# Three moves in a two-layer transformer kernel: the first layer's feed-forward steps reordered, the second attention's weights and roots moved, second-batch jobs placed among the opening chunks

**Trace summary.** How to read it: one execution, slowest core, us unless ns; L and a number is a source line. 1 busy time by engine, 2 the same in 40 slices (tenths; PEclk the granted TensorE clock), 3 DMA queues, 4 the chain that set the end, 5 groups by cost and what they waited for, 6 DMA issues and landing times. The chain is left out here.

```text
span 2847.7 us, 38702 instructions
## 1 busy us (share of the span) xinstructions
PE 2633.2 (92%) x14106; PEld 1258.1 (44%) x14106; DVE 1857.3 (65%) x3962; ACT 1268.9 (45%) x1936; POOL 850.1 (30%) x820
## 2 busy tenths in 40 slices
PE   4887999999999999788799998899999999899998
PEld 2443233333333332344465664344455454465665
DVE  6556988887877887366465334877767677366334
ACT  3332366656656667634221231255555555521221
POOL 2655032241331400166432441212111110153441
PEclk8897799999999999999899999799999999999999
DMA  3004312303303210000411663632334340301565
GB/s 122 1 1 99 51 36 39 62 18 56 60 20 51 43 26 2 1 1 1 141 34 39 146 156 97 122 55 54 57 63 63 62 68 2 111 17 50 124 161 156
DMA packets 162592, 175.76 MB, mean 62 GB/s; under 512 B 19090, under 2 KB 135762, under 8 KB 162258
## 3 DMA queue, kind: packets, MB, share of 16 engines
q1 hardware_dynamic: 146948, 152.57, 24.4%
q0 software_dynamic: 12416, 17.84, 3.8%
q10 hardware_dynamic: 3040, 2.88, 0.4%
HBM read 116.32 MB, written 56.13 MB: 61 GB/s over the span
## 5 line engine op out<-in xcount | busy, mean ns | idle before, releaser
L1853 DVE TENSOR_REDUCE a_mx<-a_bank 128x1 f32<-128x512 f32 (+3 forms) x1792 | 1035.6, 627 | 260.9 <-PE a_bank L1587 180.3
L1723 ACT ACTIVATE a_E<-a_bank 128x1024 f32<-128x1024 f32 (+3 forms) x896 | 796.0, 931 | 457.8 <-PE a_bank L1644 311.6
L1587 PE MATMUL a_bank<-a_KT,a_QT 96*128 96x512 bf16 (+4 forms) x1792 | 592.4, 376 | 26.6 <-DVE a_mx L1853 17.0
L1644 PE MATMUL a_bank<-a_QT,a_KT 99*128 99x512 bf16 (+4 forms) x1792 | 506.9, 358 | 4.2 <-DMA a_QT<-a_mT 2.3
L1659 PE MATMUL a_bank<-a_E,a_Vg 128*32 128x512 f32 (+3 forms) x3584 | 437.3, 560 | 0.7 <-ACT a_E L1723 0.7
L1587 PEld LDWEIGHTS a_bank<-a_KT,a_QT 96*128 96x128 bf16 (+1 forms) x1792 | 151.8, 98 | 516.5 <-DVE a_mx L1853 326.0
L1644 PEld LDWEIGHTS a_bank<-a_QT,a_KT 99*128 99x128 bf16 (+1 forms) x1792 | 170.3, 98 | 173.8 <-ACT a_E L1723 30.9
L1020 ACT ACTIVATE d_silu<-d_bank 128x512 f32<-128x512 f32 x96 | 57.2, 596 | 351.3 <-PE d_bank L894 345.6
L447 POOL TENSOR_TENSOR f_hl<-f_hT,f_hh 128x512 f16<-128x512 f32 x96 | 110.6, 1156 | 336.8 <-ACT f_hh L464 336.3
L1101 DVE SCALAR_TENSOR_TENSOR d_silu<-d_silu,d_bank 128x512 f32<-128x512 f32 x96 | 65.8, 685 | 202.7 <-ACT d_silu L1020 202.6
L909 PE MATMUL d_bank<-wdT,d_hT 128*128 128x256 f32 (+1 forms) x768 | 194.0, 396 | 4.2 <-DVE d_hT L1104 4.2
(11 more groups left out here) (243 smaller groups left out, 3775.6 us busy)
## 6 DMA issues: line engine op xcount, KB each, us to landing
parts<-a_parts SPq DMA_DIRECT2D x64, 384.0 KB, 2.6
a_QT<-parts SPq DMA_DIRECT2D x180, 128.0 KB, 5.7
a_KT<-parts SPq DMA_DIRECT2D x180, 128.0 KB, 8.9
d_wgu<-in_L_ffn_w_gate SPq DMA_DIRECT2D x64, 176.0 KB
d_wgu<-in_L_ffn_w_up SPq DMA_DIRECT2D x64, 176.0 KB
d_wd<-in_L_ffn_w_down SPq DMA_DIRECT2D x64, 176.0 KB
normalised<-d_xn SPq DMA_DIRECT2D x8, 1152.0 KB, 4.7
acc<-d_zero SPq DMA_DIRECT2D x2, 4224.0 KB, 15.8
```

The lines of the kernel that those rows point to most:

```text
L1587: last = nc.tensor.matmul(out[:, 0:w], QT[0:W, h, qt * P:(qt + 1) * P], KT[0:W, h, kh * HALF:kh * HALF + w], start=True, stop=not diag)
L1644: last = nc.tensor.matmul(out, KT[:, h, kt * P:(kt + 1) * P], QT[:, h, half * HALF + c0:(half + 1) * HALF], start=True, stop=not diag)
L1723: nc.scalar.activation(E[:, u % 2, 2 * pair:2 * pair + 2, c0:HALF], bank[:, 2 * pair:2 * pair + 2, c0:HALF], ACT.Exp).then_inc(exps, 1)
L1853: nc.vector.tensor_reduce(mx[:, x[1] // C % 2, j, qt, kh:kh + 1], out[:, 0:w], AX.X, ALU.max).then_inc(freed_dve, 1)
```

**Old kernel.**

| What | Before |
|---|---|
| time, median of 3 runs | 2836.43 us |
| profiled execution, its own time | 2849.46 us |
| its span | 2847.7 us |
| TensorE busy | 2633.2 us (92%) |
| VectorE busy | 1857.3 us (65%) |
| ScalarE busy | 1268.9 us (45%) |
| GpSimd busy | 850.1 us (30%) |
| mean granted clock of TensorE | 0.957 |
| transposed tokens kept, first feed-forward (first) to second call (last) | 41.9 to 1327.3 us |
| second call of the feed-forward, first transpose to last product | 1185.89 to 1364 us |

**Reference program.**

```
x = x + 0.5 * ffn0(layernorm(x))     # silu(h @ Wg.T) * (h @ Wu.T) @ Wd.T, hidden width 704, weights from integers
x = x + attention0(layernorm(x))     # 16 heads of 16, rotary turns, no mask
x = x + 0.5 * ffn0(layernorm(x))
x = x + 0.5 * moe(layernorm(x))      # rms norm, router, top 4 of 32 experts (width 176), plus a shared
                                     # expert of width 704 with its own gate; ends with inp + out
x = x + attention1(layernorm(x))     # 16 heads of 16, causal mask, a linear position bias per head
x = x + 0.5 * moe(layernorm(x))
```

```
att = softmax(q @ k.T * HD ** -0.5 + bias, axis=-1)
y = att @ v
out = y @ wo        # wo.T in the first layer
```

**Change tried.** It has five parts. In the feed-forward of the first layer all tiles are normalised by VectorE, where GpSimd did it for six of eight chunks, and VectorE's steps have a new order. There, and in the shared expert, the gate product has a semaphore of its own, so that ScalarE's tanh is released before the up product. The second attention's weights are loaded during the first mixture, into memory held since the start of the second layer. In the attention's opening, four tokens jobs, four value jobs and 3 (first attention) or 6 (second) projections of the second batch stand among the chunks, and the opening's jobs go through eight PSUM banks where it was three. In the second attention, ScalarE takes the root of the other batches' variances after the first batch's value jobs. Semaphores are cleared once more, between the first attention and the second feed-forward. GpSimd's clearing of the value tile waits until the first batch is normalised.

```diff
--- before.py
+++ after.py
@@ -139,6 +139,8 @@
         self.wuT = ctx.enter_context(self.nc.sbuf_tensor("wuT", [P, KC, FM], F32))
         self.wtT = ctx.enter_context(self.nc.sbuf_tensor("wtT", [P, KC, P], F32))
         self.wdT = ctx.enter_context(self.nc.sbuf_tensor("wdT", [P, FB, D], F32))
+        self.wqkvT = ctx.enter_context(self.nc.sbuf_tensor("wqkvT2", [P, KC, 3 * D], F32))
+        self.woT = ctx.enter_context(self.nc.sbuf_tensor("woT2", [P, KC, D], F32))
 
     def clear_semaphores(self):
 
@@ -392,7 +394,7 @@
                             for part in (xh, xl):
                                 last = nc.tensor.matmul(acc[:, j % 2, :], w[:, k, cols], part[:, s, k, :],
                                                         start=(k == 0 and part is xh), stop=(k == KC - 1 and part is xl))
-                    last.then_inc(gu_ready, 1)
+                        last.then_inc(gate_ready if acc is gate else up_ready, 1)
 
                 def down_proj(c, i):
                     if i == 0:
@@ -424,24 +426,10 @@
                     pool.wait_ge(out_s, START + t + 1)
                     nc.gpsimd.tensor_tensor(core.x[:, t, :], out[:, i % 2, :], core.x[:, t, :], ALU.add).then_inc(x_done, 1)
 
-                def normalise(c, i):
-                    t = c * CT + i
-                    if i == 0:
-                        pool.wait_ge(meaned, START + c * 3 + 2)
-                        nc.gpsimd.tensor_scalar(mean[:], mean[:], 1.0 / D, None, ALU.mult).then_inc(meaned, 1)
-                        pool.wait_ge(turned, START + c * CT)
-                        pool.wait_ge(meaned, START + (c + 1) * 3)
-                    nc.gpsimd.tensor_scalar(xn[:, i, :], core.x[:, t, :], mean[:, i:i + 1],
-                                            core.rstd[:, t:t + 1], ALU.subtract, ALU.mult).then_inc(normed, 1)
-
-                pool.wait_ge(normed, START + 2 * CT)
                 for c in range(NCH):
                     for j in range(FB):
                         if c and 1 <= j <= CT:
                             add(c - 1, j - 1)
-                        if j >= 4 and c + 2 < NCH:
-                            for i in (2 * j - 8, 2 * j - 7):
-                                normalise(c + 2, i)
                         r = hid(j)
                         pool.wait_ge(hh_ready, START + c * FB + j + 1)
                         nc.gpsimd.tensor_tensor(hl[0:r, c % 2, j, :], hT[0:r, j % 2, :], hh[0:r, c % 2, j, :], ALU.subtract).then_inc(hl_ready, 1)
...
@@ -522,6 +510,8 @@
                 def hidden(c, j):
                     n, r = c * FB + j, hid(j)
                     dve.wait_ge(silu2_s, START + n + 1)
+                    if j < FB - 1:
+                        dve.wait_ge(up_ready, START + c * (FB - 1) + j + 1)
                     if n > 1:
                         dve.wait_ge(hl_ready, START + n - 1)
                     nc.vector.scalar_tensor_tensor(out=hT[0:r, j % 2, :], in0=silu2[0:r, j % 2, :], scalar=core.hscale[0:r, j, 1:2],
@@ -564,28 +554,27 @@
                     more = c + 2 < NCH
                     for j in range(FB):
                         gated(c, j)
-                        if more and 1 <= j <= 2:
-                            mean_step(c + 2, j - 1)
-                        if j == 0 and c > 1:
-                            statistics((c - 1) * CT - 1)
-                            for t in range((c - 2) * CT, (c - 1) * CT):
-                                aggregate(t)
-                        if j >= 3 and c:
-                            statistics((c - 1) * CT + j - 3)
+                        if more and j <= 1:
+                            mean_step(c + 2, j)
+                        if j >= 2 and c:
+                            statistics((c - 1) * CT + j - 2)
                         hidden(c, j)
+                        if more and j == 1:
+                            mean_step(c + 2, 2)
+                        if more and j >= 2:
+                            normalise(c + 2, j - 2)
                         if c and 1 <= j <= CT:
                             residual(c - 1, j - 1)
                         if j == 3 and c + 1 < NCH:
                             lower_part(c + 1, 0)
                             lower_part(c + 1, 1)
-                residual(NCH - 1, 0)
-                statistics((NCH - 1) * CT - 1)
-                residual(NCH - 1, 1)
-                for t in range((NCH - 2) * CT, (NCH - 1) * CT):
-                    aggregate(t)
-                for i in range(2, CT):
+                    if c:
+                        for t in range((c - 1) * CT, c * CT):
+                            aggregate(t)
+                for i in range(CT):
                     residual(NCH - 1, i)
-                    statistics((NCH - 1) * CT + i - 2)
+                    if i > 1:
+                        statistics((NCH - 1) * CT + i - 2)
                 for i in (2, 3):
                     statistics((NCH - 1) * CT + i)
                 for t in range((NCH - 1) * CT, NT):
...
@@ -753,8 +742,13 @@
                     weights(e)
                 for r in range(NS):
                     send_xn(r)
+                if load:
+                    sp.dma_start(core.wqkvT[:], dram["L1_attn_W_qkv"].rearrange("(k p) e -> p k e", p=P)).then_inc(w_in, 16)
+                    sp.dma_start(core.woT[:], dram["L1_attn_W_o"].rearrange("(k p) e -> p k e", p=P)).then_inc(w_in, 16)
                 for e in range(DEEP, NE):
                     weights(e)
+                if load:
+                    sp.wait_ge(w_in, START + 128)
                 sp.wait_ge(added, 16 * NE)
                 for q in range(ROWS):
                     fetch(q)
@@ -808,7 +802,7 @@
                     last.then_inc(marked, 1)
 
                 pool.wait_ge(normed, START + RT)
-                pool.wait_ge(scales, START + 5)
+                pool.wait_ge(scales, START + 8)
                 for i in range(RT):
                     normalise(1, i)
                 for r in range(NS):
@@ -893,7 +887,7 @@
                         for k in range(KC):
                             last = nc.tensor.matmul(out, w[:, k, cols], xT[:, k, c * CW:(c + 1) * CW],
                                                     start=(k == 0), stop=(k == KC - 1))
-                    last.then_inc(gu_ready, 1)
+                        last.then_inc(up_ready if w is core.wuT else gate_ready, 1)
 
                 def down_proj(c, i):
 
...
@@ -1324,7 +1320,22 @@
 
     ahead_of_rows = ([("tokens", 0, n) for n in range(4)] + [("proj", 0, n) for n in range(NJ)]
                      + [("value", 0, n) for n in range(4)])
-    opening = ahead_of_rows + some(0, C + 3) + [("turn_m", 0)] + some(C + 3, C + AHEAD)
+    between = {}
+    for k in range(4):
+        between[(16 + 4 * k) if second else (44 + 4 * k)] = ("tokens", 1, k)
+        between[(31 + 4 * k) if second else (62 + 4 * k)] = ("value", 1, k)
+    EARLY = 6 if second else 3
+    for n in range(EARLY):
+        between[(33 + 4 * n) if second else (59 + 8 * n)] = ("proj", 1, n)
+    chunks_ahead = []
+    for n, x in enumerate(some(0, C + AHEAD)):
+        if n == C + 3:
+            chunks_ahead.append(("turn_m", 0))
+        chunks_ahead.append(x)
+        if n in between:
+            chunks_ahead.append(between[n])
+    opening = ahead_of_rows + chunks_ahead
+    WIDE = len(opening) - 2 * SB
     closing = [("turn_y", BG - 1, 1)] + [(kind, B - 1, n) for kind, n in
                (("turn_o", 2), ("turn_o", 3), ("out", 2), ("out", 3))]
 
@@ -1343,10 +1354,11 @@
                                    (8, "turn_o", 3), (9, "out", 2), (10, "out", 3)):
                     beside[G, u].insert(0, (kind, b - 1, k))
             if b + 1 < B:
-                for k in range(4):
-                    beside[G, 2 * k].append(("tokens", b + 1, k))
-                    beside[unit_of("value", b + 1, k)].append(("value", b + 1, k))
-                for n in range(NJ):
+                if b:
+                    for k in range(4):
+                        beside[G, 2 * k].append(("tokens", b + 1, k))
+                        beside[unit_of("value", b + 1, k)].append(("value", b + 1, k))
+                for n in range(0 if b else EARLY, NJ):
                     beside[unit_of("proj", b + 1, n)].append(("proj", b + 1, n))
         if G:
             beside[G, y_late].insert(0, ("turn_y", G - 1, 1))
@@ -1362,7 +1374,7 @@
     n_act = list(itertools.accumulate(x[0] in by_act for x in order))
     banks, earlier, holder = {}, {}, {}
     for n, x in enumerate(order):
-        own = n % 5 if n < len(ahead_of_rows) else 5 + (n - len(ahead_of_rows)) % SB
+        own = n % 5 if n < len(ahead_of_rows) else (n - len(ahead_of_rows) + 5) % 8 if n < WIDE else 5 + (n - WIDE) % SB
         banks[x], earlier[x], holder[own] = own, holder.get(own), x
 
     def freed_at(x):
...
@@ -1501,7 +1508,7 @@
                 for b in range(1, B):
                     for n in range(NJ):
```

(53 more changed lines are left out.)

**Estimate beforehand.** TensorE was taken to set the time nearly everywhere, through idle stretches and low clock. 2836 - 52 (feed-forward) - 26 (attention jobs) - 5 (weights, root) + 3 (semaphores) = 2756, stated as 2758 us, range 2725 to 2800.

**Outcome.** Change in run time: -2.9%.

The changed kernel takes 2755.65 us (median of 4 runs, 2752.43 to 2757.35) against 2836.85 us (2834.74 to 2837.34): ratio 0.9714, 95% interval 0.9697 to 0.9731, or 81 us less. The forecast was 2758 us. The profiled execution after has a span of 2755.6 us and a mean granted clock of 0.971. The profiled execution of before took 2849.46 us, 12.6 us above its own median, and that of after 2757.35 us, 1.7 us above. So the difference of the two traces (92 us) overstates the gain by 11 us; where they lie is told in the part on the hardware. The time of the kernel before varies more than its four runs here show: beside the experiments it took 2828.52 to 2851.69 us in 16 runs.

The account below looks back on a forecast made before the run.

Parts of the forecast that it names:

- The feed-forward would give 52 us: First layer's two feed-forward calls: moving four tiles per chunk to VectorE removes a 3 to 5 us stall; 52 us.
- The first call would gain more: First layer's feed-forward: 4 us gained per chunk in the first call, 2.5 in the second, over eight chunks each.
- The early release of tanh: Feed-forward: releasing the gate ahead of the up product helps where no down projection fills the wait; no separate size.
- VectorE then has about 17 us of work per chunk: Feed-forward after the move: VectorE's work per chunk comes close to TensorE's, so a smaller gain is counted.
- Moved jobs: Attentions: 16 and 21 us of work leave stretches TensorE fills; net of normalisations and low clock, 11 and 15 us.
- the forecast's own prices: Attention openings: a tokens job costs 0.98 us, a projection 1.75, a value job the same number of columns.
- The low clock would stay a cost: Attention openings: TensorE at clock 0.50, counted with the normalisations against the moved jobs' 16 and 21 us.
- Weights and root: Second attention's start: shorter wait for output weights (tiles ready some 3 us sooner), root behind value jobs; 5 us.
- Clearing the semaphores: Added clearing of semaphores: costs about 3 us.

**Why the prediction was right, and which of its terms were not.**

The main cause of the measured outcome, 2755.65 us instead of 2836.85, is that GpSimd normalised four tiles per chunk for a later chunk, in six of eight chunks, and TensorE waited behind this work: its transposes for the tiles themselves (12.2 us in the first feed-forward), its down projection for the low parts (what rounding the hidden values to 16 bits leaves over) that stood behind the tiles in GpSimd's queue (3.9 us), with the low clock behind such stalls (0.50 from 112.6 to 118.4 us, after one of them). With this normalisation alone moved to VectorE, the kernel took 2790.98 us against 2839.01 (48 us less), and both waits were gone. When GpSimd kept four instructions of that shape, with their results unused, the kernel was back at 2849.0 us, the first feed-forward at 186.6 instead of 161.0 us, and TensorE waited 16.4 us for low parts alone. The second cause is the second batch's jobs, moved into the attentions' openings, the score chunks ahead of the first exponentials: with them put back the kernel took 2833.98 us instead of 2815.7 (18 us). The forecast of 2758 us met 2755.65, but by terms whose errors partly cancelled.

- *The feed-forward would give 52 us, from GpSimd's queue and the low clock behind its stall.* Right in mechanism and nearly in size: both of its parts alone gave a ratio of 0.9818, 52 us by the ratio and 56 by the medians. The stall, said to be some 3 to 5 us per chunk, measured 4.3 us, in six chunks of eight, since the first two were VectorE's already. The forecast put it down to the low parts; in the kernel before, three quarters of TensorE's waits for GpSimd were transposes waiting for the tiles. The sum counted eight chunks where six had the stall, the first call at nearly that size and the second too low; that it met the total is in part luck.
- *The first call would gain more (4 us per chunk) than the second (2.5).* This step failed. It leans on 26 us per chunk in the first call against 22 in the second, and the 26 are misread: they take the call to run from 42 to 255 us, where its last product starts at 228.14:

```profile
228.14 0.27 PE L405 MATMUL f_down<-cdT,f_hl 64*128 64x256 f16 x1
```

  What follows up to 255 us is the attention's start, so the first call takes 23.3 us per chunk. What was left of a difference in that trace (193.1 and 183.9 us, from the root of the variances that opens the stage to that of the next) was one execution's: with the code unchanged, the first call took 184.3 and 180.3 us in the traces of two other kernels, and the second 186.4 and 186.3. With the normalisation moved both came to 161.0 and 160.2 us. The calls do the same work, and gain about the same.
- *The early release of tanh helps only where no down projection fills the wait.* Small it was: alone it gave 10 us, a fifth of what the normalisation gave. That it helps only there no run separates.
- *VectorE then has about 17 us of work per chunk, close to TensorE's.* Somewhat too much: its busy time in the stage rose from 114.4 to 123.5 us of 156.2, or 15.4 us per chunk, where TensorE has 17.2. It did not become the limit.
- *Moved jobs would leave 16 and 21 us of TensorE's work out of the attentions' main parts, and the openings would give back 5 and 6, for 26 net.* The kernel with the attention's parts alone, against the same one with the jobs put back, shows the two halves. The first held: the stretches behind the openings fell by 18.8 and 22.9 us. The second failed: the openings grew by 8.5 and 16.4, and 16.8 us stayed. The term mis-sized is what the jobs cost in the opening. I took VectorE for its limit throughout; in the second opening it was busy for 38.38 of 49.2 us after the change (32.83 of 34.1 before), and from 1742 to 1757 us TensorE was busy throughout and VectorE for 7.2 of 15 us: there TensorE had become the limit. Elsewhere TensorE itself waited 4.6 us for tiles that VectorE normalised between its maxima. TensorE's idle time before was 5.0 of 34.1 us; the fourteen jobs, 21 us by the forecast's own prices, were more than it held.
- *The low clock would stay a cost.* In the second opening this did not happen: the granted clock over it rose from 0.65 to 0.90. The Trainium skill, in TensorE: Matmul & The Clock Gate, section "What's actually happening", says that "the default state is throttled, and activity releases the throttle". The second opening agrees: it ran at 0.50 where TensorE, busy for 8.84 of 10 us, only fed VectorE's maxima, and is at 1.00 where jobs between the chunks keep it busy for all 10. The first opening rose as well, from 0.50 to 0.69 over the whole, but the busy share alone does not tell the two levels apart there: before the change the trace has TensorE busy for 5.00 of every 5 us from 271 to 306 us, at 0.50.
- *Weights and root would give 5 us.* Too little: with the weights loaded earlier as well, the second attention took 676.3 instead of 680.0 us (3.7), and with the root's new place a wait of 8.32 us ahead of the value products measured 1.92 (6.4). These 10 us are 5 more than forecast, which made up for half of the 9 that the moved jobs lacked.
- *Clearing the semaphores would cost 3 us.* From ScalarE's last instruction of the first attention to the root of the next stage it took 6.17 us instead of 5.27: 0.9.

By parts, the feed-forward's 56 and the attention's 23 us by the medians, measured alone, make 79 of the 81; with some 4 us of earlier weights it is 83, which agrees within the spread of the runs. The eight banks, which the forecast gave no term, and the root's place by themselves left the kernel at 2833.98 us against 2837.78, not told apart. The shared expert's own semaphore was not run alone; the traces show no gain in the mixture (395.3 us with it; without it 391.6 to 394.2 in the six experiments, and 397.6 in the kernel before).

**What to carry to other kernels.**

An engine with time to spare can still set the pace by the order of its queue. Before work is placed on it, ask what stands behind that work and who waits for it; background work on an engine that also has a link of the main chain belongs in pieces between the links, or elsewhere. Work moved into a stretch that another engine limits is free only up to the idle time there; what exceeds it comes back as that stretch's new length (here the openings took back 8.5 of 18.8 us and 16.4 of 22.9).

**What the runs showed of the hardware that was not expected.**

- GpSimd's tensor_scalar with two operations and scalars per partition takes 1.22 us for 128x256 elements, where VectorE takes 0.41; its plain cast of twice as many elements takes 0.61. The Trainium skill, in GPSIMD Engine Reference, section 4.1 "Engine selection", calls one-input operations "roughly line-rate". The cast fits that: VectorE's maxima over as many elements take 0.68 us. For this form the trace differs by a factor of three against VectorE, and the measurement decides.
- The same code at the same place differs in time with the clock that it is granted. The first feed-forward, with its code unchanged, took 193.1 us at a mean clock of 0.87 in one execution, 184.3 us at 0.91 in another and 180.3 us at 0.94 in a third. The first two:

```profile
37.60:230.70 193.10, 158.19 (x800) 78.39 (x800) 114.42 (x236) 70.01 (x117) 108.43 (x111) 0.87 0.00 1
```

```profile
36.80:221.10 184.30, 149.78 (x800) 76.01 (x800) 114.41 (x236) 69.96 (x116) 108.23 (x110) 0.91 0.00 1
```

  VectorE, ScalarE and GpSimd have the same busy times in both, to 0.2 us; only TensorE's differ. Most of the 11 us by which the two traces overstate the gain lie here, as far as traces of other kernels tell: 193.1 us is 8.8 to 12.8 above the other two. The first mixture of that trace, 397.6 us, is another 3.4 to 6.0 above that of the six kernels tried with the same mixture, and its second feed-forward, 183.9 us, some 2.5 below that of two with the same feed-forward. A stage with many short stalls should be read from more than one trace before a term of a sum is taken from its length.
